# Local attention's inverse norms by exp(-ln/2) and a Newton step, and ScalarE's tables loaded by hand

### What is the reference?

```python
# block 0: 16-head window attention (exp), then 8 experts (exact gelu)
# block 1: RG-LRU
rt = jax.nn.sigmoid(...); it = jax.nn.sigmoid(...)      # tanh in the kernel
a = jnp.exp(log_a * rt / C)
gated = jnp.sqrt(1.0 - a * a) * (it * x)
# block 1, second half: per layer (DEPTH = 2), DIM = 128, 8 heads of 64, N = 256 per item here
def l2norm(t):
    return t / jnp.clip(jnp.linalg.norm(t, axis=-1, keepdims=True), 1e-12)
q, k, v = jnp.split(shift_token(x) @ wqkv, 3, axis=-1)
q = l2norm(q) * qs
k = l2norm(k) * ksc
q, k = rotary_xpos(q, k)
x = x + local_attention(q, k, v) @ wo                   # softmax within windows of 64
h = layernorm(shift_token(x)) @ w1 + b1
a, g = jnp.split(h, 2, axis=-1)
x = x + (a * jax.nn.gelu(g, approximate=False)) @ w2 + b2
```

### Which lines change?

The square root of the sums of squares (`root`) and the clip and reciprocal (`inverse`) are replaced: VectorE clips the sums at 1e-24, ScalarE forms exp(-ln(s)/2) with two activations, and VectorE applies one Newton step in three instructions. ScalarE's tables are loaded by `table`, called at the head of stages: three sets, one with square root, one with exp and ln, one with gelu and tanh; a call loads only when another set was the last one loaded. The turns of all engines' stages are set anew; of these tables the diff below shows parts of ScalarE's, before and after. Two small tiles (`guess`, `step`) and two semaphores are added.

```diff
+TABLES = {"sqrt": 3, "exp": 6, "gelu": 10}
+
+
+def table(g, holds):
+
+    if g.table != holds:
+        g.table = holds
+        g.nc.scalar.add_instruction(mybir.InstLoadActFuncSet(name=g.nc.get_next_instruction_name(), ins=[], outs=[],
+                                                             act_func_set_id=TABLES[holds]))
...
         def modulations(_, p):
+            table(g, "gelu")
             act.wait_ge(in_c, 16)
...
         def exps(at):
             def stage(b, p):
+                table(g, "exp")
                 quad, k = at // 3, at % 3
...
         def decay_rate(_, p):
+            table(g, "exp")
             act.wait_ge(a.vec_in, 16)
...
         def gelu(b, p):
+            table(g, "gelu")
             for k in range(HT0):
...
         def gates_gelu(b, p):
+            table(g, "gelu")
             after(act, r_linb, b)
             nc.scalar.activation(gel[:, b, :], lin[:, p, :], ACT.Gelu).then_inc(r_gelu, 1)
...
         def gate_tanh(b, p):
+            table(g, "gelu")
             if b == 0:
...
         def decay(b, p):
+            table(g, "exp")
             after(act, r_tanh, b, 2)
             nc.scalar.activation(rt[:, b, :], rt[:, b, :], ACT.Exp, bias=half[:, 3:4], scale=half[:, 3:4]).then_inc(r_a, 1)
...
         def root(b, p):
+            table(g, "sqrt")
             after(act, r_min, b)
             nc.scalar.activation(om[:, b, :], om[:, b, :], ACT.Sqrt, bias=1.0, scale=-1.0).then_inc(r_root, 1)
...
         def out_tanh(b, p):
+            table(g, "gelu")
             after(act, o_up, b)
...
         def out_gelu(b, p):
+            table(g, "gelu")
             after(act, o_sig, b)
             after(act, o_comb, b - 2)
             nc.scalar.activation(sig[:, p, :], sig[:, p, :], ACT.Gelu, bias=one_half[:, :], scale=0.5).then_inc(o_gate, 1)
...
-            (decay_rate, 0, (10,)),
...
-            (gelu, 0, (80, 102, 121, 134,)),
...
-            (gates_gelu, 0, (119, 139, 148, 152,)),
...
-            (gate_tanh, 0, (123, 132, 144, 154,)),
-            (decay, 0, (124, 133, 145, 155,)),
-            (root, 0, (127, 135, 146, 156,)),
-            (out_tanh, 0, (137, 147, 159, 167,)),
-            (out_gelu, 0, (138, 149, 160, 168,)),
...
+            (decay_rate, 0, (20,)),
...
+            (gelu, 0, (82, 100, 122, 134,)),
...
+            (gates_gelu, 0, (118, 132, 142, 152,)),
...
+            (gate_tanh, 0, (119, 133, 144, 154,)),
+            (decay, 0, (124, 135, 146, 155,)),
+            (root, 0, (127, 136, 147, 156,)),
+            (out_tanh, 0, (138, 148, 161, 169,)),
+            (out_gelu, 0, (139, 149, 162, 170,)),
...
...
+        table(g, "gelu")
         in_turn(*a.scalar(act), *f.scalar(act), *l.scalar(act))
...
-        def inverse(i, p):
-            since(dve, s_root, i)
-            nc.vector.tensor_scalar(ss[:, p, :, :], ss[:, p, :, :], 1e-12, None, ALU.max).then_inc(s_clip, 1)
-            since(dve, s_clip, i)
+        def clip(i, p):
+            since(dve, s_ss, i, CH)
+            nc.vector.tensor_scalar(ss[:, p, :, :], ss[:, p, :, :], 1e-24, None, ALU.max).then_inc(s_clip, 1)
+
+        def inverse_norms(i, p):
+
+            since(dve, s_guess, i)
             since(dve, s_kn, i - 2, CH)
-            nc.vector.reciprocal(rn[:, p, :, :], ss[:, p, :, :]).then_inc(s_rn, 1)
+            r, t = guess[:, p, :, :], step[:, p, :, :]
+            nc.vector.tensor_tensor(t, r, r, ALU.mult).then_inc(s_newton, 1)
+            since(dve, s_newton, i, 2, 1)
+            nc.vector.scalar_tensor_tensor(t, t, -0.5, ss[:, p, :, :], ALU.mult, ALU.mult).then_inc(s_newton, 1)
+            since(dve, s_newton, i, 2)
+            nc.vector.scalar_tensor_tensor(rn[:, p, :, :], t, 1.5, r, ALU.add, ALU.mult).then_inc(s_rn, 1)
...
-        def root(i, p):
-            since(act, s_ss, i, CH)
-            nc.scalar.activation(ss[:, p, :, :], ss[:, p, :, :], ACT.Sqrt).then_inc(s_root, 1)
+        def first_guess(i, p):
+            table(g, "exp")
+            since(act, s_clip, i)
+            since(act, s_rn, i - 2)
+            nc.scalar.activation(guess[:, p, :, :], ss[:, p, :, :], ACT.Ln).then_inc(s_log, 1)
+            since(act, s_log, i)
+            nc.scalar.activation(guess[:, p, :, :], guess[:, p, :, :], ACT.Exp, scale=-0.5).then_inc(s_guess, 1)
...
         def exps(c):
             def stage(i, p):
+                table(g, "exp")
                 since(act, s_negm, i, CH, c + 1)
                 since(act, s_pt, i - 1, CH, c + 1)
...
         def gelu(k):
             def stage(i, p):
+                table(g, "gelu")
                 since(act, s_up, i, HT1, k + 1)
...
-            (square(0), 0, (157, 166, 176, 196, 256, 265, 273, 284,)),
...
-            (square(3), 0, (163, 173, 190, 208, 261, 272, 283, 293,)),
-            (root, 0, (165, 177, 193, 211, 264, 274, 286, 300,)),
-            (exps(0), 0, (172, 186, 206, 221, 275, 287, 302, 315,)),
-            (exps(1), 0, (174, 189, 207, 222, 276, 290, 303, 316,)),
-            (exps(2), 0, (179, 198, 214, 230, 281, 295, 309, 322,)),
...
-            (exps(3), 0, (180, 199, 215, 236, 282, 299, 310, 326,)),
...
-            (gelu(0), 0, (244, 247, 253, 258, 336, 340, 348, 351,)),
-            (gelu(1), 0, (245, 251, 254, 262, 337, 343, 349, 353,)),
-            (gelu(2), 0, (246, 252, 257, 263, 338, 344, 350, 354,)),
...
+            (square(0), 0, (157, 167, 176, 194, 254, 265, 274, 283,)),
...
+            (square(3), 0, (163, 174, 189, 204, 260, 270, 282, 299,)),
+            (first_guess, 0, (164, 178, 193, 209, 264, 271, 285, 303,)),
+            (exps(0), 0, (173, 190, 207, 221, 272, 286, 301, 315,)),
+            (exps(1), 0, (175, 191, 208, 222, 273, 287, 302, 316,)),
+            (exps(2), 0, (180, 199, 215, 232, 277, 292, 307, 324,)),
...
+            (exps(3), 0, (183, 201, 216, 235, 280, 294, 308, 326,)),
...
+            (gelu(0), 0, (244, 247, 253, 261, 337, 340, 347, 352,)),
+            (gelu(1), 0, (245, 251, 257, 262, 338, 344, 349, 353,)),
+            (gelu(2), 0, (246, 252, 258, 263, 339, 346, 350, 354,)),
...
```

More of the change, by code:

```diff
@@ L93, in build @@
         g.nc, g.I, g.O = nc, I, O
+        g.table = None
         g.stored = nc.alloc_semaphore(name="stored")
@@ L311, in sync @@
         return (
[L312 to L323, removed]
+            (load(0), 0, (1,)),
+            (load(1), 0, (4,)),
+            (load(2), 0, (2,)),
+            (load(3), 0, (5,)),
+            (load(4), 0, (13,)),
+            (load(5), 0, (6,)),
+            (load(6), 0, (0,)),
+            (load(7), 0, (9,)),
+            (load(8), 0, (7,)),
+            (load(9), 0, (16,)),
+            (load(10), 0, (12,)),
+            (load(11), 0, (11,)),
             (stack, 0, (17, 21, 25, 31,)),
@@ L541, in tensor @@
[L541 to L566, removed]
+            (first_modulations, 0, (15,)),
@@ new lines, in tensor @@
+            (xT, 0, (13, 30, 46, 107,)),
+            (proj_q, 0, (18, 31, 59, 112,)),
+            (out_bias, 0, (32,)),
+            (proj_k, 0, (20, 37, 65, 118,)),
+            (proj_v, 0, (22, 42, 80, 143,)),
+            (scores(0), 0, (49, 84, 122, 171,)),
+            (scores(1), 0, (50, 85, 124, 175,)),
+            (scores(2), 0, (52, 89, 125, 177,)),
+            (scores(3), 0, (53, 95, 129, 180,)),
+            (scores(4), 0, (55, 96, 133, 184,)),
+            (neg_t(0), 0, (57, 92, 134, 181,)),
@@ new lines, in tensor @@
+            (scores(5), 0, (56, 98, 137, 189,)),
+            (neg_t(1), 0, (58, 103, 141, 196,)),
+            (scores(6), 0, (61, 99, 142, 190,)),
+            (scores(7), 0, (62, 104, 145, 192,)),
+            (scores_t(0), 0, (63, 101, 144, 193,)),
+            (scores(8), 0, (66, 106, 146, 197,)),
+            (scores_t(1), 0, (64, 102, 148, 201,)),
+            (scores(9), 0, (67, 113, 152, 210,)),
+            (scores_t(2), 0, (68, 108, 149, 203,)),
+            (scores_t(3), 0, (70, 120, 156, 207,)),
@@ new lines, in tensor @@
+            (neg_t(2), 0, (71, 110, 160, 205,)),
+            (scores(10), 0, (69, 115, 153, 211,)),
+            (scores_t(4), 0, (74, 121, 158, 208,)),
+            (scores(11), 0, (72, 116, 163, 219,)),
+            (scores_t(5), 0, (75, 123, 161, 220,)),
+            (values(0), 0, (73, 114, 162, 214,)),
+            (scores_t(6), 0, (86, 126, 173, 221,)),
+            (back(0), 0, (77, 117, 164, 218,)),
+            (values(1), 0, (81, 128, 170, 229,)),
+            (neg_t(3), 0, (79, 119, 168, 223,)),
@@ new lines, in tensor @@
+            (scores_t(7), 0, (87, 127, 174, 232,)),
+            (back(1), 0, (82, 130, 172, 238,)),
+            (scores_t(8), 0, (90, 131, 178, 233,)),
+            (values(2), 0, (97, 136, 186, 243,)),
+            (scores_t(9), 0, (91, 132, 182, 235,)),
+            (scores_t(10), 0, (93, 138, 183, 237,)),
+            (back(2), 0, (100, 139, 194, 246,)),
+            (scores_t(11), 0, (94, 140, 187, 239,)),
+            (values(3), 0, (105, 147, 199, 248,)),
+            (back(3), 0, (109, 157, 202, 250,)),
```

(151 more changed lines are left out.)

336 lines of the change are left out of this document (116 added, 220 removed).

### What does the profiler show before the change?

How to read it: one execution, slowest core, us unless ns; L and a number is a source line. 1 busy time by engine, 2 the same in 40 slices (tenths; PEclk the granted TensorE clock), 3 DMA queues, 4 the chain that set the end, 5 groups by cost and what they waited for, 6 DMA issues and landing times.

```text
span 388.7 us, 8470 instructions; the slowest of 8 cores (384.2 to 388.7 us)
## 1 busy us (share of the span) xinstructions
PE 336.9 (87%) x2971; PEld 251.0 (65%) x2971; DVE 260.7 (67%) x648; ACT 255.9 (66%) x635; POOL 208.6 (54%) x238
## 2 busy tenths in 40 slices
PE   6789989888999989867578699999987789899995
PEld 2375556555776656545355477788975566688884
DVE  5444446547765666678799989653699988863365
ACT  2203544445667678788769899997554678988642
POOL 4631252443353625335586987936268879763320
PEclk9668999999999999898789899999999989999999
DMA  6443102001000910000100160111010140021001
GB/s 121 131 83 91 68 18 72 13 21 63 3 1 6 262 46 0 3 0 13 67 6 11 42 186 8 42 30 51 15 68 15 40 110 3 3 43 41 3 2 54
DMA packets 17105, 18.03 MB, mean 46 GB/s; under 512 B 3886, under 2 KB 13736, under 8 KB 17064
## 3 DMA queue, kind: packets, MB, share of 16 engines
q1 hardware_dynamic: 16824, 17.30, 16.2%
q10 hardware_dynamic: 240, 0.20, 0.3%
HBM read 7.46 MB, written 0.52 MB: 21 GB/s over the span
## 4 chain that ended last, share of the span: by engine, by line
PE 52%; DVE 17%; POOL 11%; issue 10%; ACT 5%; DMA 3%; SPq 0%; DVEq 0%; POOLq 0%; ACTq 0%
PE bank L1786 5%; PE bank L1867 3%; PE bank L1974 3%; PE bank L1923 3%; PE bank L464 2%; PE bank L1884 2%; POOL l_probs L2242 2%; PE bank L1837 2%; PE bank L1908 2%; POOL l_qk L2227 2%; PE bank L1985 2%; PE bank L485 2%; PE bank L114 2%; PE bank L175 2%; DVE l_ra L2089 2%
## 5 line engine op out<-in xcount | busy, mean ns | idle before, releaser
L753 POOL TENSOR_SCALAR_AFFINE_SELECT a_probs<-a_probs 128x512 f32<-128x512 f32 x48 | 29.8, 643 | 39.8 <-ACT a_probs L839 39.7
L2332 ACT ACTIVATE l_probs<-bank,l_negm 128x128 f32<-128x128 f32 x128 | 45.4, 382 | 2.3 <-DVE l_negm L2122 2.2
L2227 POOL TENSOR_TENSOR l_qk<-l_ra,l_rb 128x512 f32<-128x512 f32 x32 | 40.9, 1281 | 9.9 <-DVE l_rb L2093 9.6
L670 DVE TENSOR_REDUCE a_negm<-bank 128x2 fp32r<-128x512 f32 (+1 forms) x48 | 32.2, 687 | 20.8 <-PE bank L420 11.8
L2242 POOL TENSOR_TENSOR l_probs<-l_probs,l_rec 128x512 f32<-128x512 f32 x32 | 34.9, 1102 | 14.6 <-DVE l_rec L2129 14.5
L1786 PE MATMUL bank<-l_wsplit,l_hsplit 128*128 128x512 f32 x96 | 33.3, 461 | 9.6 <-POOL l_hsplit L2220 5.3
L2235 POOL TENSOR_TENSOR l_qk<-l_qk,l_rn 128x512 f32<-128x512 f32 x32 | 33.4, 1062 | 5.6 <-DVE l_rn L2106 5.2
L839 ACT ACTIVATE a_probs<-bank 128x512 f32<-128x512 f32 x48 | 26.9, 595 | 8.3 <-PE bank L464 7.4
L114 PE MATMUL bank<-still 128*128 128x512 bf16 x73 | 28.1, 455 | 1.3 <-DVE still L696 1.3
L2122 DVE TENSOR_REDUCE l_negm<-bank 128x4 f32<-128x512 f32 x32 | 20.8, 682 | 11.7 <-PE bank L1867 11.7
L2332 ACT ACTIVATION_READ_ACCUMULATOR l_probs<-bank,l_negm 128x1 f32 x128 | 28.3, 221 | 0.0
(11 more groups left out here) (270 smaller groups left out, 938.2 us busy)
## 6 DMA issues: line engine op xcount, KB each, us to landing
l_hv<-l_hsplit SPq DMA_DIRECT2D x8, 256.0 KB, 2.3
l_ve<-l_v SPq DMA_DIRECT2D x8, 256.0 KB, 3.2
a_k_dense<-a_qk_halves SPq DMA_DIRECT2D x12, 128.0 KB
l_wqkv<-in_wqkv SPq DMA_DIRECT2D x2, 768.0 KB, 6.4
a_q_apart<-a_qk_halves SPq DMA_DIRECT2D x42, 32.0 KB
l_hs<-l_h SPq DMA_DIRECT2D x8, 128.0 KB, 2.0
l_ve<-l_v SPq DMA_DIRECT2D x8, 128.0 KB, 3.3
l_w<-in_w SPq DMA_DIRECT2D x2, 341.0 KB, 5.1
```

Source lines behind the costliest of these rows:

```text
L670: nc.vector.tensor_reduce(negm[:, p, h:h + n, 0 if k == 0 else 1], sbank[at % 2][:, :].rearrange("p (h k) -> p h k", h=n), axis=AX_X, op=A ...
L753: nc.gpsimd.affine_select(heads, heads, [[0, QUAD], [later, P]], ALU.is_ge, 0.0, base=0, channel_multiplier=-later).then_inc(s_keep, 1)
L2227: nc.gpsimd.tensor_tensor(qk[:, p, c, :, :], ra[:, c % 2, :, :], rb[:, c % 2, :, :], ALU.add).then_inc(s_sum, 1)
L2332: last = nc.scalar.activation(probs[:, c, k, :], sbank[c % 2][:, k * P:(k + 1) * P], ACT.Exp, bias=negm[:, p, c, k:k + 1], accum_out=rsum[ ...
```

### How fast was the old version?

| what | value |
|---|---|
| time, median of 3 runs | 389.67 us |
| the profiled execution's own time | 390.43 us |
| its span (slowest core; all cores 384.2 to 388.7) | 388.7 us |
| TensorE (PE) busy | 336.9 us, 87% |
| VectorE (DVE) busy | 260.7 us, 67% |
| ScalarE (ACT) busy | 255.9 us, 66% |
| GpSimd (POOL) busy | 208.6 us, 54% |
| chain that ended last | PE 52%, DVE 17%, POOL 11%, issue 10%, ACT 5%, DMA 3% |

### What did the forecast say?

No single engine was taken to bound the kernel where the change acts most. Roughly -2.4 - 6 + 1 = -7.4 gave 382 us, 381 us with a tighter start of the local part; 8 in 10 between 373 and 390.

### Faster or slower?

Change in run time: -2.8%.

The changed kernel took 378.92 us (median), the kernel before 390.02 us beside it: a ratio of 0.9715, with a 95% interval of 0.9682 to 0.9749, 11 us faster. In some runs the cores of one die showed a lower granted clock and took longer (in one run of the changed kernel 0.89 to 0.91 and 382.6 to 386.4 us, on the other die 0.96 and 376.3 to 377.5 us): the ratios leave those runs out, while the times are medians over all runs. The span of the slowest core fell from 388.7 to 376.7 us.

A forecast was written before the change was run, and what follows sets the result against it.

The forecast's parts named there:

- the loads: Whole kernel, sets counted along the new turns: about 25 table loads instead of 41, some 20 us less on ScalarE.
- about 2.4 us: Near 170 to 187 us: of three loads directly on the path the first must stay, the others save about 2.4 us.
- a third of the 18 us freed in the local part: Local part: TensorE's and VectorE's own work stays, so about a third of ScalarE's freed 18 us counts, 6 us.
- the longer inverse: Last sum to GpSimd's product: 0.5 us more latency a unit, at most 4 us in 8 units, about 1 us lost.
- The other side: Newton chain waits behind queued VectorE work in every unit, GpSimd starves: 12 us lost against 8 won, about 394 us.

### Why the prediction came out right in the total and wrong in where

The forecast was 381 us, faster; measured were 378.92 us against 390.02, 11.1 us less. Its split of the gain did not hold. That the total came so close is partly luck: two terms missed by several us each, one too small and one too large.

**The main cause.** The gain needs three things together. The loads by hand alone, in the old turns and with the old square root, took 386.05 us (ratio to the kernel before 0.9896), about 4 us less. The new turns alone, with automatic loads and the square root, took 390.31 us (1.0020): nothing. New turns and hand loads together, still with the square root, took 383.04 us (0.9848), some 7 us less than the same turns with automatic loads. Putting exp(-ln/2) with its Newton step on top gave the rest, down to 378.92 us (0.9715). So hand loads and the order that fits them made 6 to 7 of the 11 us, and the new inverse norms 4 to 5; with the old turns those norms made the kernel 5 to 7 us slower (386.05 to 391.47 us, 0.9896 to 1.0068). Of each pair of figures one comes from the times and one from the ratios, as the runs were made on two chips.

**Where it lies.** Taken as medians over the cores, from the first exps of block 0 to the start of the local part (its first split of the input) the kernel became 7.0 us shorter (135.3 to 128.3), the stretch ahead of it 1.5 us (40.0 to 38.5), the local attention with its feed-forward 1.7 us (210.6 to 208.9). The part that the change is named after gave the least for its size. About 1 us of the 7.0 may be TensorE's clock: its mean granted clock there was 0.98 to 0.99 before and 0.99 to 1.00 after, and 0.03 of it went with 2 to 3 us between cores of one run (an estimate from these figures).

**Step: the loads.** Counting sets along the new turns gave about 25 loads for 41; there were 25. A load takes 1.283 us, and in the timeline the next activation starts 1.30 us after the load does (149.06 to 150.36 us). The sets that the forecast counted on held in the trace: of the 14 loads in the local part three are left, and tanh and gelu in the RG-LRU's output share one.

**Step: "about 2.4 us" for loads directly on the path from the RG-LRU into the local part. This term was sized too small.** It counted two loads seen on the chain of one core. Only the one at 171.95 us lies ahead of the local part's first split at 177.3 us; the other, at 185.66 us, lies behind it. Measured, the stretch up to that split fell by 7.0 us. A load between tanh and gelu is on the chain where ScalarE makes the local part's input right behind the gelu: with new turns and automatic loads ScalarE ran tanh at 167.43 us, a load at 167.92, gelu at 169.22; by hand the gelu follows the tanh by 0.50 us. In that stretch hand loads alone gave 3.1 us (135.3 to 132.2), the turns alone 2.3 (to 133.0), both 8.0 (to 127.3): more than their sum. Clock and change are mixed in these medians, but cores at the same mean granted clock of 0.97 say the same: 134.5 to 135.0 us with hand loads alone, 133.0 to 133.1 with the turns alone, 129.3 with both. Why the two help each other is not shown beyond the one load.

**Step: a third of the 18 us freed in the local part, 6 us, less 1 us for the longer inverse, and no price for the new turns there. The sum of 5 us was too large.** Measured: 1.7 us. In the new turns the new norms, with 11 loads fewer, did shorten the local part by 4.7 us (213.6 to 208.9), close to the forecast. But the new turns themselves made it longer, by 4.3 us with automatic loads (210.6 to 214.9) and by 5.2 us with hand loads (208.4 to 213.6), and the forecast had put this at nothing; hand loads alone gave 2.2 us (210.6 to 208.4). In the old turns the 11 loads bought nothing: with hand loads, the new functions and the Newton step left out, the local part took 208.9 us, with the square root 208.4. ScalarE was busy for over 27 of 30 us there, and that busy share did not tell how much of the freed time would come through.

**Step: the longer inverse, 0.5 us a unit, "mostly beside other work". The size held, the place depended on the turns.** On the slowest core, from the end of the last sum to the end of the inverse, a unit took 1.69 us on average before and 2.17 us with the old turns and the new functions. Bare, the Newton step cost 6.8 us: with it left out in the old turns the time fell from 391.47 to 384.69 us, and GpSimd's wait for the inverse norms from 9.7 to 4.4 us. In the new turns a unit took 2.82 us, but 2.63 us with the square root as well: there the order itself makes this stretch long, the new functions add 0.2 us, and GpSimd waits little for either (5.7 and 5.1 us in all). VectorE at the same unit of both orders, first old turns and new functions, in order of time (start, us, what):

```profile
287.98 0.18 DVE L2130 TENSOR_SCALAR l_ss<-l_ss 128x32 f32<-128x32 f32 x1
288.07 0.48 DVE L2193 SCALAR_TENSOR_TENSOR l_hm<-bank,l_b,l_gel 128x256 f32<-128x256 f32 x1
288.72 0.19 DVE L2137 TENSOR_TENSOR l_step<-l_guess 128x32 f32<-128x32 f32 x1 [0.17 <-ACT l_guess L2355]
288.94 0.19 DVE L2139 SCALAR_TENSOR_TENSOR l_step<-l_step,l_ss 128x32 f32<-128x32 f32 x1
289.17 0.19 DVE L2141 SCALAR_TENSOR_TENSOR l_rn<-l_step,l_guess 128x32 f32<-128x32 f32 x1
```

and in the changed kernel:

```profile
283.29 0.77 DVE L2130 TENSOR_SCALAR l_ss<-l_ss 128x32 f32<-128x32 f32 x1
283.98 0.86 DVE L2193 SCALAR_TENSOR_TENSOR l_hm<-bank,l_b,l_gel 128x256 f32<-128x256 f32 x2
284.76 0.17 DVE L2137 TENSOR_TENSOR l_step<-l_guess 128x32 f32<-128x32 f32 x1
284.97 0.19 DVE L2139 SCALAR_TENSOR_TENSOR l_step<-l_step,l_ss 128x32 f32<-128x32 f32 x1
285.20 0.19 DVE L2141 SCALAR_TENSOR_TENSOR l_rn<-l_step,l_guess 128x32 f32<-128x32 f32 x1
```

Both orders put other units' work between the clip (L2130) and the Newton step (L2137 to L2141), and in both VectorE hardly waits for ScalarE's guess: 0.7 us in all with the old turns, 0.9 us with the new. What differs is how long GpSimd waits for the norms, 9.7 and 5.7 us. Which of the new turns bring that about is not shown.

**The other side.** The way to a slower kernel that was named, a Newton chain that starves GpSimd under turns that fit worse, is what the old turns showed: GpSimd's wait for the inverse norms went from 5.2 to 9.7 us and the time to 391.47 us, 0.7% slower. The forecast called for 394 us there.

**Left open.** Which engine's new turns matter most was not tried, nor the new order ahead of the local part with the old order and the square root in it.

### What carries over to other kernels?

Look for table loads between two activations that follow each other on one chain (tanh then gelu, ln then exp); on the chain of the new turns alone one put 1.32 us between the tanh's end and the gelu's start (167.90 to 169.22 us), against 0.03 us by hand (163.74 to 163.77). What a load beside other engines' work costs depends on the order: the same eleven loads in the local part cost nothing in the old order and, net of the longer inverse, 4.7 us in the new. When a step gets a longer latency, do not judge it in the old order alone: the same new inverse norms cost 5 to 7 us in the order as it was and gained 4 to 5 us in the order set anew. And give a new order a price of its own in a forecast. A gain of several parts is read from a grid of runs with one part put back at a time, since here no part alone gave more than about a third of it.

### What did the runs show of the hardware?

Some short VectorE instructions lasted until a GpSimd instruction beside them had ended. Of the 32 clip and Newton instructions (128x32 elements) on the changed kernel's slowest core, 23 took 0.14 to 0.20 us and nine took 0.32 to 1.07 us. The answer on the tile of the sums (duration ns min/median/max):

```profile
L2130 DVE TENSOR_SCALAR l_ss<-l_ss x8: 142/190/1068, 181.2 to 326.5; 128x32 f32<-128x32 f32 x8
...
L2139 DVE SCALAR_TENSOR_TENSOR l_step<-l_step,l_ss x8: 191/193/1055, 182.1 to 327.9; 128x32 f32<-128x32 f32 x8
```

Each of the nine started while GpSimd was inside an instruction and ended 0.03 to 0.05 us after that one did. The longest of L2139, below GpSimd's instruction that ends at 313.49 us, ends at 313.54:

```profile
312.45 1.04 POOL L2278 TENSOR_TENSOR l_probs<-l_probs,l_rec 128x512 f32<-128x512 f32 x1 [0.99 <-DVE l_rec L2164]
...
312.49 1.05 DVE L2139 SCALAR_TENSOR_TENSOR l_step<-l_step,l_ss 128x32 f32<-128x32 f32 x1
```

No run moved GpSimd's work away to test it, and it did not show beside every GpSimd instruction: beside one of 0.70 us at 181.53 us VectorE's (at 181.90 us) took 0.19 us. With automatic loading gelu and then tanh ran without a load between them (175.46 and 176.78 us in the kernel before), tanh and then gelu did not (184.95 and 186.74 us, a load of 1.28 us between). Exp and then ln had a load between them as well (31.30 and 32.81 us, the load at 31.52); with the loads by hand the same two ran without one (45.13 and 45.37 us in the changed kernel).
